# One set of attention sums instead of two, and a norm that forms all divisors at once

**Profiler page.** How to read it: one execution, slowest core, us unless ns; L and a number is a source line. 1 busy time by engine, 2 the same in 40 slices (tenths; PEclk the granted TensorE clock), 3 DMA queues, 4 the chain that set the end, 5 groups by cost and what they waited for, 6 DMA issues and landing times.

```text
span 4197.4 us, 110553 instructions
## 1 busy us (share of the span) xinstructions
PE 3369.0 (80%) x23918; PEld 3076.3 (73%) x23919; DVE 3234.2 (77%) x10223; ACT 2758.7 (66%) x5730; POOL 3092.6 (74%) x3139
## 2 busy tenths in 40 slices
PE   6877777777777777777773999999999999999953
PEld 4766666666666666666663989888898989898942
DVE  5777777777777777777778878888787878787857
ACT  4655555555555555555555988888898989898812
POOL 6777777777777777777764777777777777777773
PEclk8999999999999999999996999999999999999955
DMA  7322222222222222222221222222222222222221
GB/s 156 64 59 59 59 59 59 58 58 59 58 58 58 58 58 58 59 58 58 58 57 55 60 60 59 59 56 59 60 59 59 59 60 59 60 59 59 51 53 39
DMA packets 223821, 253.68 MB, mean 60 GB/s; under 512 B 101041, under 2 KB 172722, under 8 KB 223458
## 3 DMA queue, kind: packets, MB, share of 16 engines
q0 software_dynamic: 99520, 211.68, 21.9%
q1 hardware_dynamic: 123938, 38.78, 3.9%
HBM read 238.61 MB, written 14.02 MB: 60 GB/s over the span
## 4 chain that ended last, share of the span: by engine, by line
POOL 37%; PE 26%; issue 23%; DVE 7%; DMA 4%; DVEq 2%; ACT 1%; POOLq 1%; SPq 0%; ACTq 0%
POOL rows L509 37%; PE psU L769 15%; PE psP L750 7%; DMA rows<-x_rows,idx_g 2%; PE psP L680 1%; DMA rows<-hi_rows,idx_g 1%; DVE hj L1428 1%; DVE picks L1401 1%; DVE S L1407 1%; PE psU L627 1%; PE psU L631 1%; ACT x_sb L946 1%; DVEq L1428 1%; DVE acc L1183 0%; ACT picks L916 0%
## 5 line engine op out<-in xcount | busy, mean ns | idle before, releaser
L509 POOL DMA_INDIRECT rows<-hi_rows,idx_g x1664 | 1615.5, 971 | 512.3 <-issue 494.4
L509 POOL DMA_INDIRECT rows<-x_rows,idx_g x1420 | 1394.2, 982 | 446.4 <-issue 413.2
L769 PE MATMUL psU<-x_parts,picks 128*128 128x256 f32 x9408 | 1247.9, 289 | 61.2 <-DVE picks L1401 58.6
L769 PEld LDWEIGHTS psU<-x_parts,picks 128*128 128x128 f32 x9408 | 1171.5, 194 | 71.0 <-issue 58.8
L627 PE MATMUL psU<-rows,ident 128*128 128x272 f32 x1664 | 493.2, 420 | 396.5 <-DMA rows<-hi_rows,idx_g 377.3
L916 ACT ACTIVATE picks<-picks,one_col 128x512 fp32r<-128x512 f32 x1152 | 742.9, 708 | 0.0
L750 PE MATMUL psP<-rows,S 128*128 x3328 | 578.7, 312 | 182.0 <-DVE hj L1428 79.8
L1407 DVE TENSOR_SCALAR S<-psC,neg_local_g,weight_g 128x128 f32<-128x128 f32 x1680 | 677.4, 404 | 0.1
L1428 DVE TENSOR_TENSOR hj<-hj,psP 128x129 f32 x1664 | 473.2, 284 | 256.8 <-PE psP L750 205.3
L750 PEld LDWEIGHTS psP<-rows,S 128*128 128x128 f32 x3328 | 482.6, 205 | 253.3 <-issue 233.1
L627 PEld LDWEIGHTS psU<-rows,ident 128*128 128x128 f32 x1664 | 291.3, 195 | 505.7 <-DMA rows<-hi_rows,idx_g 302.8
(11 more groups left out here) (173 smaller groups left out, 3317.9 us busy)
## 6 DMA issues: line engine op xcount, KB each, us to landing
rows<-hi_rows,idx_g POOLq DMA_INDIRECT x1664
rows<-x_rows,idx_g POOLq DMA_INDIRECT x1420
starts<-starts_flat SPq DMA_DIRECT2D x832, 8.0 KB
starts<-starts_flat SPq DMA_DIRECT2D x832, 0.1 KB
ST<-edge_rows SPq DMA_DIRECT2D x48, 256.0 KB
through<-through_flat SPq DMA_DIRECT2D x208, 0.5 KB
hi_rows<-rows SPq DMA_DIRECT2D x12, 272.0 KB, 3.9
x_rows<-x_sb SPq DMA_DIRECT2D x7, 448.0 KB, 3.0
```

Of the source, the lines that this page charges most:

```text
L509: pool.indirect_dma_start(rows[:, slot(G) + k, 0:width], None, table, bass.IndirectOffsetOnAxis(ap=idx_g[:, slot(G) // K, k:k + 1], axis=0)) \
L769: mm = pe.matmul(U[:, e, :], picks[:, t % OHS, e * P:e * P + P], x1_parts_r[:, t, :, :].rearrange("p h c -> p (h c)"), start=(t == 0 and e ...
```

**Starting point.**

| | before |
|---|---|
| median of three runs | 4201.24 us |
| profiled execution, its own time | 4199.2 us |
| its span | 4197.4 us |
| granted TensorE clock, mean | 0.938 |
| PE busy | 3369.0 us (80%) |
| VectorE busy | 3234.2 us (77%) |
| GpSimd busy | 3092.6 us (74%) |
| ScalarE busy | 2758.7 us (66%) |
| first layer's additions (first to last start) | 145.9 to 2224.1 us |
| second layer's first gather | 2279.25 us |

**Computes.**

```python
# layer 0: attention over the edges that end in a node, 8 heads of 16 channels
hi = x[src] @ w1;  hj = x[dst] @ w2
logits = (leaky_relu(hi + hj, 0.3) * a).reshape(-1, 8, 16).sum(-1)
exp = jnp.exp(logits - segment_max(logits, dst)[dst])
out = segment_sum(hi * exp / segment_sum(exp, dst)[dst], dst)
x = layernorm(x + out)
# layer 1: mean of the sources, weighted by the edges
enhanced = segment_sum(x[src] * w[:, None], dst) / segment_sum(w, dst)
x = layernorm(x + x * 0.7 + enhanced * 0.3)     # where the weights' sum is over 1e-8
```

**Patch.**

`acc` keeps its size and place in memory, but only its second half is used, as one set of sums of 49+1 tiles. GpSimd clears that half only. Each of VectorE's additions now waits for the one directly before it, and the rescaling covers one set. In the norm the merges are gone. VectorE makes all 49 tiles' divisors with two operations, scales chunks 0 and 1, and adds chunk 0 to `x_sb` itself; GpSimd adds the other six.

```diff
-        acc = sb("acc", [P, NA, 2, WX])
+        acc_all = sb("acc_all", [P, 2, NA, WX])
+        acc = acc_all[:, 1, :, :]
...
-            pool.memset(acc[:, :, :, :], 0.0).then_inc(fills2, 1)
+            pool.memset(acc, 0.0).then_inc(fills2, 1)
...
-            def merge(c):
-
-                pool.tensor_tensor(acc[:, chunk(c), 0, 0:C], acc[:, chunk(c), 0, 0:C], acc[:, chunk(c), 1, 0:C], ALU.add) \
-                    .then_inc(fin_merged[0], 1)
-
             def final0():
-                merge(0)
-                merge(1)
-                for c in range(CHUNKS):
-                    if c + 2 < CHUNKS:
-                        merge(c + 2)
-                    if c % 2 == 1:
-                        pool.wait_ge(fin_w[0], c + 1)
-                        pool.tensor_tensor(x_sb[:, chunk(c), :], x_sb[:, chunk(c), :], work[:, 1], ALU.add).then_inc(fin_x[0], 1)
+                for c in range(1, CHUNKS):
+                    pool.wait_ge(fin_w[0], c + 1)
+                    pool.tensor_tensor(x_sb[:, chunk(c), :], x_sb[:, chunk(c), :], work[:, c % 2], ALU.add).then_inc(fin_x[0], 1)
...
-                if not (early(Q, 1) and k < 2):
-                    dve.wait_ge(done, q * K + (k - 1))
-                at = acc[:, ds(tile_of[k], 1), k % 2, 0:width].rearrange("p o w -> p (o w)")
+                if not (early(Q, 1) and k == 0):
+                    dve.wait_ge(done, q * K + k)
+                at = acc[:, ds(tile_of[k], 1), 0:width].rearrange("p o w -> p (o w)")
...
-            def scales0(part, n):
+            def scales0():
                 v = fin_small[0]
-                den = acc[:, part, :, C:WX]
-                dve.tensor_tensor(den[:, :, 0, :], den[:, :, 0, :], den[:, :, 1, :], ALU.add).then_inc(v, 1)
-                dve.wait_ge(v, n + 1)
-                dve.tensor_scalar(den[:, :, 0, :], den[:, :, 0, :], 1e-30, None, ALU.max).then_inc(v, 1)
-                dve.wait_ge(v, n + 2)
-                dve.reciprocal(den[:, :, 0, :], den[:, :, 0, :]).then_inc(v, 1)
-                dve.wait_ge(v, n + 3)
+                den = acc[:, 0:NT, C:WX]
+                dve.tensor_scalar(den, den, 1e-30, None, ALU.max).then_inc(v, 1)
+                dve.wait_ge(v, 1)
+                dve.reciprocal(den, den).then_inc(v, 1)
+                dve.wait_ge(v, 2)
...
             def scale_sums0(c):
-                dve.wait_ge(fin_merged[0], c + 1)
-                if c >= 2:
-                    dve.wait_ge((fin_even, fin_x[0])[c % 2], c // 2)
+                if c == 2:
+                    dve.wait_ge(fin_first, 1)
+                elif c > 2:
+                    dve.wait_ge(fin_x[0], c - 2)
...
             def statistics(rnd, c):
                 if rnd == 0:
-                    dve.wait_ge((fin_even, fin_x[0])[c % 2], c // 2 + 1)
+                    if c == 0:
+                        dve.wait_ge(fin_first, 1)
+                    else:
+                        dve.wait_ge(fin_x[0], c)
...
             def final0():
-                scales0(chunk(0), 0)
+                scales0()
                 scale_sums0(0)
-                add_x0(0)
-                scales0(slice(CT, NT), 3)
+                scale_sums0(1)
+                add_first()
                 for c in range(CHUNKS):
-                    if c + 1 < CHUNKS:
+                    if c >= 1 and c + 1 < CHUNKS:
                         scale_sums0(c + 1)
                     statistics(0, c)
-                    if c % 2 == 1 and c + 1 < CHUNKS:
-                        add_x0(c + 1)
                     if c >= 1:
                         factors(0, c - 1)
                 factors(0, CHUNKS - 1)
```

More of the change, by code:

```diff
@@ L233, in graph_kernel @@
         msg_ready, sums_ps, added = sems("msg_ready sums_ps added")
-        raw_zero, raw_in, raw_turn, turned_ps, src_turned, place_made, fin_even = sems(
-            "raw_zero raw_in raw_turn turned_ps src_turned place_made fin_even")
+        raw_zero, raw_in, raw_turn, turned_ps, src_turned, place_made, fin_first = sems(
+            "raw_zero raw_in raw_turn turned_ps src_turned place_made fin_first")
         idx1_ready, local1_ready, S1_ready, sums1_ps, added1, iota_ps = sems(
@@ L1159, in scale_first @@
                 tile = ds(tile_of[0], 1)
-                num = acc[:, tile, :, 0:C].rearrange("p o e (h c) -> p (o e) h c", h=HEADS)
-                den = acc[:, tile, :, C:WX].rearrange("p o e h -> p (o e) h")
-                dve.tensor_tensor(num, num, rescale[:, parity(Q), :].rearrange("p (e h o) -> p e h o", e=1, o=1).to_broadcast([P, 2, HEADS, CH]),
+                num = acc[:, tile, 0:C].rearrange("p o (h c) -> p (o h) c", h=HEADS)
+                den = acc[:, tile, C:WX].rearrange("p o h -> p (o h)")
+                dve.tensor_tensor(num, num, rescale[:, parity(Q), :].rearrange("p (h o) -> p h o", o=1).to_broadcast([P, HEADS, CH]),
                                   ALU.mult).then_inc(rescaled, 1)
-                dve.tensor_tensor(den, den, rescale[:, parity(Q), :].rearrange("p (e h) -> p e h", e=1).to_broadcast([P, 2, HEADS]),
-                                  ALU.mult).then_inc(rescaled, 1)
+                dve.tensor_tensor(den, den, rescale[:, parity(Q), :], ALU.mult).then_inc(rescaled, 1)
             def messages(Q, j):
@@ L1292, in scale_sums0, with add_first @@
             def scale_sums0(c):
-                dve.wait_ge(fin_merged[0], c + 1)
-                if c >= 2:
-                    dve.wait_ge((fin_even, fin_x[0])[c % 2], c // 2)
+                if c == 2:
+                    dve.wait_ge(fin_first, 1)
+                elif c > 2:
+                    dve.wait_ge(fin_x[0], c - 2)
                 dve.tensor_tensor(work[:, c % 2].rearrange("p t (h c) -> p t h c", h=HEADS),
-                                  acc[:, chunk(c), 0, 0:C].rearrange("p t (h c) -> p t h c", h=HEADS),
-                                  acc[:, chunk(c), 0, C:WX].rearrange("p t (h o) -> p t h o", o=1).to_broadcast([P, CT, HEADS, CH]),
+                                  acc[:, chunk(c), 0:C].rearrange("p t (h c) -> p t h c", h=HEADS),
+                                  acc[:, chunk(c), C:WX].rearrange("p t (h o) -> p t h o", o=1).to_broadcast([P, CT, HEADS, CH]),
                                   ALU.mult).then_inc(fin_w[0], 1)
-            def add_x0(c):
-                dve.wait_ge(fin_w[0], c + 1)
-                dve.tensor_tensor(x_sb[:, chunk(c), :], x_sb[:, chunk(c), :], work[:, 0], ALU.add).then_inc(fin_even, 1)
+            def add_first():
+                dve.wait_ge(fin_w[0], 1)
+                dve.tensor_tensor(x_sb[:, chunk(0), :], x_sb[:, chunk(0), :], work[:, 0], ALU.add).then_inc(fin_first, 1)
             def mix_x1(c):
```

**Outcome.** The kernel needs nearly the same time, 0.5% more.

The changed kernel takes 4221.52 us (median of 6 runs, 4216.04 to 4225.18) against 4201.4 us before (6 runs): 1.005 times, interval 1.0037 to 1.0063. It is slower by 20 us, outside the forecast range.

A forecast was written before the change was run, and what follows sets the result against it. The prediction took GpSimd's gathers to bound the first layer's loop. From 4201 us it took 5.7 for the start and 10 for the norm and added 2.5 for draining: about 4188 us, range 4176 to 4199.

The forecast's parts named there:

- The start: Before the first gather: GpSimd's halved clearing takes about 5.7 us, ends at 10.1 us, and everything behind starts 5.7 us earlier.
- The norm: Between the layers: without merges, ScalarE's normalisation begins near 12 us instead of 22.2; 10 us off, 6 to 12.
- its five terms: Norm, VectorE after the last addition: limit 0.39, reciprocal 2.63, two scalings of 1.09, an addition of 1.06; 6.4 us in all.
- The loop: First layer: GpSimd's gathers stay the limit; chained additions cost VectorE 1 to 3.5 us more per group of some 20 us.
- more idle time beside it: First layer's loop: VectorE's idle time besides its 3 us per group of waits for PE; no size given.
- strongest counter-case: First layer: chained additions, addresses formed behind each wait, fill VectorE's idle time; 0.5 us in each of 104 groups, 4240 us.
- The draining: After the first layer's gathers: about 34 us remain, where the chained additions cost 1 to 4 us, taken as 2.5.
- The 34 us: First layer's end: the draining said to remain when the gathers are over, about 34 us.

**Why the prediction was wrong.**

The main cause of the slowdown is the wait of each addition for the one directly before it. Put alone into the kernel before, it made it 46 us slower (4237.01 against 4190.83 us). The changed kernel loses only 20 us since its norm is 13.7 us shorter, its first gather starts 5.5 us earlier, and its loop, in which only one set is rescaled, is 7.0 us shorter over 93 of 104 groups than with the wait alone.

1. The start: that the shorter clearing would bring everything forward by 5.7 us. Right as far as the first gather. VectorE's first operation fell from 8.52 to 2.78 us, and the first gather came 5.5 us earlier. How much of it is left in the whole time is not settled: up to the first rescaling of the sums it was 5.8 us between these two kernels, and only 1.5 to 2.6 us between three other kernels on one chip, two with the long clearing and one with the short one.

2. The norm: that it would be 10 us shorter, 6 to 12. The mechanism was right and the size too small: 13.7 us. The first statistics came at 6.2 us behind the last addition (6.4 forecast, though its five terms add up to 6.3) and ScalarE's normalisation at 11.5 (12 forecast). The term that was mis-sized is ScalarE's pace behind that, put at 4.0 to 4.4 us a chunk in both kernels: it was 4.4 before and 3.9 after, 3.0 us over the chunks. With the two sets and the old wait put back under the new norm, the norm still took 41.1 us and the kernel took 9 us less than before (6 to 14).

3. The loop: that 1 to 3.5 us more per group would vanish in VectorE's idle time, and the gathers would go on setting the pace. This step failed, and it was the overlap that failed. The cost was 3.2 us per group, within that range: nine additions of a group directly follow another one, and these start 0.60 us apart instead of 0.21 (medians). Against it the prediction set 3 us of waits for PE's logits and "more idle time beside it". Only the waits could be filled: they fell from 276.8 to 3.2 us, 2.9 us per group. The idle time beside them did not shrink, and VectorE's idle time as a whole was 499.6 us of 2,000 before and 510.2 after. By these figures 2.9 of the 3.2 us vanished in the waits, and the rescaling of one set instead of two saved 0.13 us (292 instead of 427 ns); about 0.2 us are left over, and the loop took 0.22 us more per group. The pace passed to VectorE, and the gathers waited 63.9 us for rows to come free instead of 11.6. From the first gather to the last it took 22.4 us more. The prediction had named this as its strongest counter-case, at 0.5 us per group and 4240 us, and gave a slower kernel a chance of 0.08, although the upper end of its own cost, 3.5 us, lay above the 3 us of waits.

4. The draining: that it would cost 2.5 us, 1 to 4, on about 34 us. This step failed too; it cost 16.1 us, on 40.3. The 34 us are GpSimd's idle time behind another operation of its own, and not the stretch from the last gather. Behind the last gather there is no GpSimd to hide behind, and VectorE came to it with a backlog: 63 additions were left against 52, and VectorE worked 7.4 us longer. Its idle time grew by 8.6 us, with 13.1 us of waits for the addition before, 0.2 before. The prediction had no term for the backlog, which comes from the pace lost in the loop.

Why an addition costs 0.60 us: where the additions went to fixed places, with no register instructions to form an address and the chained wait kept, they started 0.32 us apart and the kernel took 4157.78 us. In the kernel before, the same register instructions stood ahead of each addition, and additions that follow each other directly started 0.18 us apart where other work ran ahead of them and 0.33 us where little did. Only both together, the wait on the addition directly before and the address formed behind that wait, give 0.60 us. In the changed kernel's trace the register instructions (45, 45 and 69 ns) all start behind the end of the addition before, since the wait stands on the first of them. A kernel with the address formed ahead of the wait was not run.

The Trainium skill, Perfetto Trace Analysis, section Per-engine timelines, describes a queue in which a VectorE instruction waits for its semaphores while the sequencer decodes the next, and shows an instruction that the sequencer handles alone waiting in the sequencer itself. By that rule a wait on a register instruction holds up all behind it, and one on the addition does not. The traces agree: 0.32 us with the wait on the addition, 0.60 us with it on the register instruction ahead.

**What to carry to other kernels.**

Before a wait is tightened, look at what it stands on in the order of instructions: where an operand's address comes from a register, a wait for the operation just before costs that operation's end and the address behind it, here 0.60 instead of 0.21 us from one operation to the next. Multiply it by those uses in a group that directly follow one another, here nine of 16, and hold it against the waits for other engines that this engine can give up, here 3.0 us per group, and not against all of its idle time. If the two are near each other the engine takes over the pace, and where the pipeline drains both the cost and a backlog show. Two buffers that look like a waste in the norm (13.7 us there) can be what keeps a chain of 1,664 short operations apart.

**What the runs showed of the hardware that was not expected.**

- GpSimd's clearing holds up VectorE only in some operations. The conversion of 13 columns at the start ended with the clearing in all five traces, at 15.8 us with the long one and at 10.1 us with the short one. The scaling of sums, 128x896, took 1.09 us beside a clearing in the norm before, as long as with GpSimd idle. Beside GpSimd's merges, which read the same memory, it took 2.36 us. The Trainium skill, SBUF — State Buffer, section SBUF: two separate sides, calls the port that both engines use an exclusive lock, held for the whole instruction. It names two kinds of VectorE operations that compete for it: those in a 2-port mode, and those with two SBUF inputs, the latter only against a GpSimd operation that reads SBUF. The two scalings, with two SBUF inputs each, agree with that: 1.09 us beside the clearing, which reads nothing, and 2.36 us beside the merges, which read. The conversion has one input, so it would have to be of the first kind; no run here shows its mode.

- The clock granted to TensorE in the loop, from 160 to 2160 us, was 0.92 in the changed kernel and 0.98 in the one before, a mean between the levels of 1.2 and 2.4 GHz:

```profile
160.00:2160.00 2000.00, 1526.05 (x10244) 1340.52 (x10242) 1500.44 (x4633) 1097.50 (x2955) 1521.99 (x1567) 0.98 0.27 59
...
160.00:2160.00 2000.00, 1616.09 (x10086) 1423.66 (x10087) 1489.83 (x4552) 1082.85 (x2908) 1500.34 (x1552) 0.92 0.27 58
```

  The first line is of the kernel before, the second of the changed one. In each, the second and third numbers are the stretch's length and TensorE's busy time, which rose from 1526.05 us for fewer matmuls; 1500.44 and 1489.83 are VectorE's busy time. With the additions 0.60 us apart TensorE stood still for up to 5.1 us at a time ahead of its sums. The lower clock came with the additions that start 0.60 us apart (0.92 as well with the chained wait put alone into the kernel before, 0.97 with the wait chained and the additions at fixed places). It did not set the pace of the loop, as VectorE waited only 3.2 us for the logits.
